# Masking two of three exp units of layer 0 on GpSimd instead of TensorE

**Profile.** The page is one execution under the profiler, slowest core; times in us unless marked ns, Lnnn a source line. Parts: engine busy times, 40 slices in busy tenths (PEclk is TensorE's granted clock), DMA queues, the critical chain, the costliest instruction groups (busy, mean ns, idle before and its releaser), DMA issues.

```text
span 2820.8 us, 46948 instructions
## 1 busy us (share of the span) xinstructions
PE 2237.2 (79%) x18459; PEld 1395.8 (49%) x18459; DVE 1632.6 (58%) x2490; ACT 1284.5 (46%) x2486; POOL 169.9 (6%) x62
## 2 busy tenths in 40 slices
PE   2599999647888896498989898989889898465578
PEld 1266766424566664245444454545454444344356
DVE  4556655346565654476675857575757667543331
ACT  1154554313444543174656556565647465211133
POOL 0111010011001100001010100001010101000000
PEclk8599999867998986598989898989999898756679
DMA  3634432034343411000000000000000000013200
GB/s 72 75 59 62 73 52 40 1 49 60 58 69 49 65 21 56 0 11 1 12 1 12 1 12 1 12 1 12 0 11 2 1 12 1 22 70 84 63 1 7
DMA packets 101694, 85.46 MB, mean 30 GB/s; under 512 B 43245, under 2 KB 96786, under 8 KB 101082
## 3 DMA queue, kind: packets, MB, share of 16 engines
q1 hardware_dynamic: 101466, 82.28, 16.8%
HBM read 42.52 MB, written 0.41 MB: 15 GB/s over the span
## 4 chain that ended last, share of the span: by engine, by line
PE 51%; DVE 24%; issue 7%; DMA 7%; ACT 6%; SPq 5%; DVEq 1%; ACTq 0%
PE psum L543 48%; DVE arena L1882 5%; DMA ctxT<-in_ctxT 4%; DVE M L1845 2%; DVE n L1770 2%; DVE arena L1508 2%; ACT arena L1249 2%; DVE arena L1830 1%; DMA arena<-arena 1%; SPq L436 1%; SPq L429 1%; ACT arena L1272 1%; SPq L394 1%; DMA late<-arena 1%; DMA M<-arena 1%
## 5 line engine op out<-in xcount | busy, mean ns | idle before, releaser
L1120 ACT ACTIVATE arena<-psum 121x800 f32<-121x800 f32 (+2 forms) x400 | 334.6, 838 | 367.9 <-PE psum L543 363.7
L543 PE MATMUL psum<-arena,ctxk 121*128 121x400 f32 (+3 forms) x1024 | 345.4, 485 | 32.9 <-ACT arena L1266 24.9
L1249 ACT ACTIVATE arena<-psum,rk 121x100 f32<-121x100 f32 (+2 forms) x1248 | 306.8, 369 | 92.4 <-DVEq L1778 80.0
L1508 DVE TENSOR_REDUCE arena<-psum 100x1 f32<-100x722 f32 x256 | 223.0, 905 | 174.2 <-PE psum L543 172.7
L1503 DVE CUSTOM_DVE_ANT_0 arena<-psum,arena 100x722 bf16<-100x722 f32 x256 | 225.4, 908 | 167.7 <-PE psum L543 166.2
L543 PE MATMUL psum<-qeff,xkT 128*121 128x400 f32 (+2 forms) x832 | 301.4, 505 | 19.8 <-DVEq L1835 19.6
L543 PE MATMUL psum<-arena 121*9 121x100 f32 (+3 forms) x6928 | 289.1, 262 | 7.4 <-ACT arena L1329 4.8
L543 PEld LDWEIGHTS psum<-arena,ctxk 121*128 121x128 f32 (+2 forms) x1024 | 181.8, 199 | 161.7 <-issue 63.7
L543 PE MATMUL psum<-late,xkT 128*121 128x512 f32 (+2 forms) x452 | 233.0, 645 | 23.1 <-issue 21.1
L543 PEld LDWEIGHTS psum<-qeff,xkT 128*121 128x121 f32 (+2 forms) x832 | 147.1, 182 | 184.0 <-issue 111.6
L1882 DVE TENSOR_TENSOR arena<-arena,mB 121x1600 f32<-121x1600 f32 (+1 forms) x96 | 221.0, 2362 | 2.4
(11 more groups left out here) (419 smaller groups left out, 2939.0 us busy)
## 6 DMA issues: line engine op xcount, KB each, us to landing
ctxT<-in_ctxT SPq DMA_DIRECT2D x25, 722.0 KB, 4.7
arena<-arena SPq DMA_DIRECT2D x48, 181.5 KB, 6.6
late<-arena SPq DMA_DIRECT2D x48, 181.5 KB, 6.7
arena<-arena SPq DMA_DIRECT2D x48, 179.5 KB, 6.8
late<-arena SPq DMA_DIRECT2D x48, 179.5 KB, 6.6
ctxT<-in_ctx SPq DMA_DIRECT2D x9, 665.5 KB
ctxk<-in_ctx SPq DMA_DIRECT2D x8, 665.5 KB
arena<-in_e_W SPq DMA_DIRECT2D x2, 2048.0 KB, 10.3
```

The costliest lines, as they stand in the source:

```text
L543: return pe.matmul(o, l, r, start=start, stop=stop, skip_group_check=True, **k)
L1120: act.activation(P3[0:r, d % PROBS, :].rearrange("p (a k) -> p a k", a=2), slot(s, r, GROUP), ACT.Exp).then_inc(ring.emptied["act"], 1)
L1249: i = act.activation(S_all[0:r, c, h * T:(h + 1) * T], bank(2 * s + k // 4, r, GROUP)[:, (k % 4) * T:(k % 4 + 1) * T], ACT.Copy, scale=rk[ ...
L1508: i = dve.tensor_reduce(top, slot(s, T, KQ), AX.XY, ALU.max)
```

**Timings so far.**

| | before |
|---|---|
| time, median of 3 runs | 2822.72 us (2820.25 to 2835.14) |
| the profiled execution's own time; its span | 2822.96 us; 2820.8 us |
| PE, DVE, ACT, POOL busy in the span | 79%, 58%, 46%, 6% |
| PE, DVE, ACT, POOL busy from 300 to 400 us (layer 0's attention) | 95.49, 60.67, 51.06, 11.74 us |
| granted PE clock, 200 to 500 us | 1.00 |
| one exp of 121 x 800 on ACT (x400, both layers) | 838 ns |
| one mask matmul (121 x 400, bf16, x384), first to last moment | 344 ns |

**Reference program.**

```python
attn = jnp.einsum('bhqc,bhkc->bhqk', qh, kh) * SCALE
attn = jnp.where(mask == 0, -jnp.inf, attn)
attn = jax.nn.softmax(attn, axis=-1)
out = jnp.einsum('bhqk,bhkc->bhqc', attn, vh)
```

**Patch.** In layer 0, units 0 and 1 of every three (128 of 192) get no mask matmuls. After their exp, POOL multiplies the 32-bit patterns of the probabilities in place by an int32 mask of 0 or 1, and PE's weighing of such a unit waits for POOL instead of ACT. DVE makes the int32 mask once in the setup, in a tile that is not used yet. The third unit stays as it was. POOL takes its multiplications and its key splits in the order of the list.

```diff
+        keep = ctxk[:, :, :].rearrange("p c d -> p (c d)")[:, 0:NCH * T].bitcast(I32).rearrange("p (c q) -> p c q", c=NCH)
...
+        def masked_late(u):
+            return u % 3 < 2
+
+        lates = [(b, u) for b in range(B) for u in range(2 * NCH) if masked_late(u)]
...
                 order.append((kind, j, u, "act"))
+                if layer == 0 and masked_late(u):
+                    order.append(("keep", j, u, None))
                 unweighed.append((kind, j, u))
...
-                def scores(s, r, kst, key0, q, rows, c):
-                    if layer == 0:
+                def scores(s, r, kst, key0, q, rows, c, with_mask):
+                    if with_mask:
                         for i in range(2):
                             mm(bank(2 * s + i, r, GROUP), identb[0:r, 0:r], bc(maskb[0:r, c, :], [r, 4, T], 1), stop=False)
...
-                               kst[0:rows, pair, key0:key0 + r], q[0][0:rows, pair, :], start=layer == 1)
+                               kst[0:rows, pair, key0:key0 + r], q[0][0:rows, pair, :], start=not with_mask)
...
-                    pe.wait_ge(ring.emptied["act"], ring.emptied_count(exp, b, u))
+                    if layer == 0 and masked_late(u):
+                        pe.wait_ge(sem("a0_probs_kept"), lates.index((b, u)) + 1)
+                    else:
+                        pe.wait_ge(ring.emptied["act"], ring.emptied_count(exp, b, u))
...
                     if kind == "keys" and u == 1:
                         split_keys(layer, (ring.emptied["act"], ring.emptied_count("keys", b, 1)), b + 1)
+                    if kind == "keep":
+                        r, c = ROWS[u // 2], u // 2
+                        d = ring.probs("exp", b, u)
+                        pool.wait_ge(ring.emptied["act"], ring.emptied_count("exp", b, u))
+                        v = P3[0:r, d % PROBS, :].bitcast(I32).rearrange("p (h q) -> p h q", h=8)
+                        pool.tensor_tensor(v, v, bc(keep[0:r, c, :], [r, 8, T], 1), ALU.mult
+                                           ).then_inc(sem("a0_probs_kept"), 1)
...
+            link(dve.tensor_scalar(keep[0:CK, 0:NCH - 1, :], mi[0:CK, 0:NCH - 1, :], 0, None, ALU.not_equal))
+            link(dve.tensor_scalar(keep[0:LAST, NCH - 1, :], mi[0:LAST, NCH - 1, :], 0, None, ALU.not_equal))
```

More of the change, by code:

```diff
@@ L643, in attention @@
                             pe.wait_ge(sem(p + "shift_placed_0"), 32 * (b + 1))
-                        scores(s, ROWS[u // 2], stacks[b % 2], u // 2 * CK, (queries[b % 3], 4 * (u % 2)), SHIFT + 4, u // 2)
+                        scores(s, ROWS[u // 2], stacks[b % 2], u // 2 * CK, (queries[b % 3], 4 * (u % 2)), SHIFT + 4, u // 2,
+                               layer == 0 and not masked_late(u))
                     elif kind == "own_exp":
@@ L647, in attention @@
                             pe.wait_ge(sem(p + "shift_placed_1"), 32 * (b + 1))
-                        scores(s, T, own_keys_st, 0, (queries[b % 3], 4 * u), SHIFT + 8, None)
+                        scores(s, T, own_keys_st, 0, (queries[b % 3], 4 * u), SHIFT + 8, None, False)
                     elif kind == "weigh":
```

**Forecast.** Layer 0's attention was taken as PE-bound (95% busy); a gain of about 30 us, less 42, 7, about 1.5 and some 12, made about 32 us slower: 2855 us, between 2805 and 2935.

**After the run.** Slower: a run takes 1.3% more time than it did.

| | before | after |
|---|---|---|
| time, median | 2821.9 us (4 runs) | 2862.56 us (4 runs, 2854.74 to 2864.35) |
| the profiled execution's own time; its span | 2822.96; 2820.8 us | 2863.33; 2860.8 us |
| layer 0's attention ends (start of DVE's residual add) | 521.1 us | 556.6 us |
| granted PE clock, 200 to 300 and 300 to 400 us | 1.00, 1.00 | 0.90, 0.90 |
| POOL busy in the span | 169.9 us | 374.4 us |

The ratio is 1.013, with a 95% interval of 1.0099 to 1.0161. Layer 0's attention is 35.5 us longer. The end of layer 0's attention is therefore a sharper measure here than the whole time.

The account below looks back on a forecast made before the run.

Parts of the forecast that it names:

- The stall: Layer 0, six key splits: unit 9's multiply queues behind POOL's split, so PE waits some 7 us each, 42 us together.
- The clock: Layer 0, after the waits at the key splits: PE's clock may fall, costing some 12 us.
- The multiply: POOL's int32 multiply of 800 elements: 1.63 us at the f32 subtraction rate, 1.79 us at the repeated-operand product rate.
- the chain of exp and two multiplies: Layer 0's attention: exp with hand-overs (1.15 us) and two multiplies hold three units at 4.6 to 4.9 us, before 5.25.
- not 30: Layer 0's attention: PE's saving of about 44 us for 128 masks shrinks to 20 to 40, entered as about 30 us.
- the batch 7 us longer: Layer 0's last batch, without max work: PE's units are shorter, and exp plus two multiplies cost some 7 us.
- The setup: Making the int32 mask once before the attention costs about 1.5 us.

**Why the prediction was right, and which step was wrong.**

The kernel became 40.7 us slower (2821.9 to 2862.56 us), where 32 us had been predicted (2855 us). The main cause is an order, not a price. POOL takes its multiplies and its key splits (two subtractions with a copy on ACT between them) from one queue. Six times a unit's multiply stood behind a whole split, with the wait for the copy inside it. PE stood 6.76 us each time at the weighing, the matmuls that use that unit's masked probabilities: 40.6 us. With only the 12 multiplies at the splits, the whole loss was there (2870.0 us). With all 128 multiplies and the second subtraction moved behind those at the split, the kernel took 2811.5 us, and layer 0's attention ended 37.9 us earlier than with the change.

Layer 0's attention ended 35.5 us later than before. The terms read there are: 23.8 us gained by PE's lighter work (measured with the multiplies left out), 40.6 us lost in the stalls, about 12 us in the lower clock behind them, 4.7 us in ten short waits for the multiply in the last batch, and 2.0 us at seven turns between batches, where the multiply slowed a DVE copy. This makes 35.5 us; it is good to some 3 us, since single falls of the clock worth some 2.3 us stand in the runs behind the first and the third term.

- The stall: "some 7 us each, 42 us together" was predicted and 40.6 us measured, with the mechanism as described.
- The clock: "some 12 us" was put in without a row to work it from. The granted clock showed a mean of 0.51 for 6 us behind a stall, and filling the stalls with other matmuls brought layer 0's end 11.7 and 13.3 us forward. The Trainium skill, page "TensorE: Matmul & The Clock Gate", Part 1, says that the lower clock is the default and that activity releases the higher one; the trace agrees, with 1.00 before a stall, 0.51 behind it and 1.00 again.
- The multiply: 1.63 to 1.79 us was estimated from f32 operations of POOL, 1.605 us measured.
- The step that failed is the chain of exp and two multiplies, which was to hold three units (two of them without mask matmuls) at 4.6 to 4.9 us. (The terms it names, 1.15 us and two multiplies of 1.63 to 1.79, add up to 4.4 to 4.7.) Beside max work, the scores for the next batch's row maxima, three units did take 4.91 us, but with the multiplies left out they took 4.91 us too. What holds them is a PSUM slot that DVE has not emptied: the second of the two lighter units starts its scores behind that wait and gained nothing. That wait was already in the trace of the kernel before, 0.28 us at the weight load, and became 0.62 us. So the gain there was 0.34 us for three units, some 19 us in seven batches, and not 30. That 4.91 us lay next to the range foreseen is luck.
- In the last batch, which has no max work, the chain did hold PE, but three units took only 3.64 to 3.82 us there, against 3.21 us without the multiplies and about 3.9 us before. The prediction had the batch 7 us longer than before; from the last turn to layer 0's end it took 41.1 us against 41.4. The two errors, some 11 us of gain too much and 7 us of cost too much, largely cancelled, and this too is luck.
- The setup: 1.5 us was predicted, and the first max work starts 1.55 us later (85.92 to 87.47 us).

Some 5 us of the 40.7 lie behind layer 0, and their cause stays open. In the profiled executions layer 1's attention took 11.1 us more after the change and layer 2's 5.1 us less, both with the same code; in the profiles of these kernels layer 1's alone takes anything from 524 to 536 us.

**What to carry to other kernels.**

Before work moves to an engine that is idle 94% of the time, look at what it does in the other 6% and what that waits for: an in-order queue turns another engine's wait into the new consumer's. Here the place of one subtraction in that queue decided between 2862.6 and 2811.5 us. Taking work off the busy engine pays only until the next resource holds it: two matmuls, together 0.34 us, went away in each of two units, and beside max work a PSUM slot took the gain of one of them. Such a holder can be looked for in the trace before: here the wait of 0.28 us at the mask matmuls, which grew to 0.62 us when they went.

**What the runs showed of the hardware.**

- An int32 multiply on POOL, in place and with one operand repeated along the free dimension, took 1605 ns for 121 x 800 elements, 2.0 ns an element, the same as f32 subtractions (2.94 us for 1444 elements). The Trainium skill, page "GPSIMD Engine Reference", section 3.1, gives 4497 ns for an f32 add of 2048 elements; by it, an estimate for 800 would be 1.76 us, and the measured time is 9% less.
- With units 9 and 10 given back to PE, each of the six waits of 1.87 or 1.88 us was followed by a mean clock of 0.50 to 0.67 over the next 5 us. With the second subtraction moved, two waits of about 1.16 and 1.05 us, 6 us apart, left the clock at 1.00 at all six splits. The length of the last wait alone did not decide it: of seven waits of 1.16 or 1.17 us at the turns between batches in that run, one was followed by a mean of 0.50 over 5 us, and six by 1.00. Five of the eight profiles show one such fall, those of the kernel before and of the change none.
- A DVE copy of 100 x 16 f32 elements took 0.18 us alone and 0.46 to 0.47 us beside an int32 multiply on POOL, at all seven places in the change where the two met, and ended with the multiply. The DVE reduction right before it, 100 x 32 elements beside the same multiply, kept its 0.19 us.
- Matmuls added in layer 0 changed PE's unexplained gaps in layer 2, whose code is the same: 50.0 us in 14 with 26 matmuls added at six places, 8.9 us in 2 with 29, and 19.8 to 21.6 us in 7 in the profiles of the other six kernels. No run here shows what these gaps are. They can hide an effect of 10 us in the whole time, so the stretch itself has to be read.
